# Mean squares by matmuls with a constant tile in a cross-attention kernel, and the inverse root by Ln and Exp on ScalarE

### Which function is being tuned?

```python
def layer_norm(x, gamma, beta):
    mu = jnp.mean(x, axis=-1, keepdims=True)
    var = jnp.mean(jnp.square(x - mu), axis=-1, keepdims=True)
    return (x - mu) * jax.lax.rsqrt(var + EPS) * gamma + beta

text_p = jnp.einsum('bld,dh->blh', H_l, W_text) + b_text
audio_p = jnp.einsum('bsd,dh->bsh', H_a, W_audio) + b_audio
Q = layer_norm(text_p, g1, beta1)
K = layer_norm(audio_p, g2, beta2)
V = audio_p
scores = jnp.einsum('blh,bsh->bls', Q, K) * scale
alpha = jax.nn.softmax(scores, axis=-1)
H_hyper = jnp.einsum('bls,bsh->blh', alpha, V)
H_hyper = jnp.einsum('blh,hk->blk', H_hyper, W_out) + b_out
return layer_norm(H_hyper + H_l, g_out, beta_out)
```

### What does the change do?

The sum of the squares, now left in the last part of the squares tile, is split into a high and a low float32r part. Two matmuls with a 128x128 tile that holds 1/512 everywhere average it over the partitions, and the mean stands on all partitions of PSUM at once. ScalarE takes the inverse root there in place, as exp(-0.5 ln(mean + eps)). The two groups of transposes, the sums along the rows and the powers on GpSimd go. K's mean is taken in the middle of the second part of Q's projection, Q's after the context product. The context product waits for each batch of probabilities separately, and the queues of ScalarE, VectorE and GpSimd are put in another order in places; a table set for ScalarE is named at the start.

```diff
+        mean_of = sb("mean_of", [P, P], F32R)
+        eps = sb("eps", [P, 1])
...
-            def turn_sum(i, to, summed, turned):
-
-                pe.wait_ge(summed, i + 1)
-                transposes(to, [square_sum[:, t * P:(t + 1) * P] for t in range(T)]).then_inc(turned, 1)
-
-            def spread_rs(i, to, rs, rstd, spread):
-
-                pe.wait_ge(rstd, i + 1)
-                transposes(to, [rs[:, t:t + 1].broadcast_to([P, P]) for t in range(T)]).then_inc(spread, 1)
+                for d in range(DT) if part is None else (part, part + 1):
+                    nc.tensor.matmul(wide[h][:], wt_hi[:, d, cols], xT_hi[:, d, :], start=(d == 0), stop=False)
+                    nc.tensor.matmul(wide[h][:], wt_hi[:, d, cols], xT_lo[:, d, :], start=False, stop=False)
+                    done = nc.tensor.matmul(wide[h][:], wt_lo[:, d, cols], xT_hi[:, d, :], start=False, stop=(d == DT - 1))
+                if part != 0:
+                    done.then_inc(q_done, 1)
+
+            def mean_squares(i, to, sq_hi_made, sq_lo_made, var):
+
+                pe.wait_ge(sq_hi_made, i + 1)
+                nc.tensor.matmul(to, mean_of[:], sq_hi[:], start=True, stop=False)
+                pe.wait_ge(sq_lo_made, i + 1)
+                nc.tensor.matmul(to, mean_of[:], sq_lo[:], start=False, stop=True).then_inc(var, 1)
...
                 if d == 0:
                     pe.wait_ge(c_split, T * (j + 1))
-                    pe.wait_ge(pT_split, NB * j + batches[-1] + 1)
...
                 for b in batches:
+                    if d == 0:
+                        pe.wait_ge(pT_split, NB * j + b + 1)
...
                 project_q(i, 0)
-                turn_sum(i, turn[0], k_summed, k_sum_turned)
-                project_q(i, 1)
-                spread_rs(i, turn[0], k_rs, k_rstd, k_rs_spread)
+                project_q(i, 1, 0)
+                mean_squares(i, turn[0][:], k_sq_hi, k_sq_lo, k_var)
+                project_q(i, 1, 2)
...
-                turn_sum(i, turn[1], q_summed, q_sum_turned)
                 if first:
                     fold_weights(1)
                 else:
                     pe.wait_ge(k_normed, HT * (i + 1))
                     probs_context(j, 2)
+                mean_squares(i, turn[1][:], q_sq_hi, q_sq_lo, q_var)
+                if not first:
 
                     pe.wait_ge(q_centred, HT * i + 2)
                     output_part(j, 0, 0)
                     output_part(j, 0, 1)
                     output_part(j, 1, 0)
-                spread_rs(i, turn[1], q_rs, q_rstd, q_rs_spread)
...
+            def rstd_of(i, of, var, log, rstd):
+
+                act.wait_ge(var, i + 1)
+                nc.scalar.activation(of[:], of[:], ACT.Ln, bias=eps[:]).then_inc(log, 1)
+                act.wait_ge(log, i + 1)
+                nc.scalar.activation(of[:], of[:], ACT.Exp, scale=-0.5).then_inc(rstd, 1)
...
+            nc.scalar.preload_act_table_set("natural_log_exp_and_others")
+            act.wait_ge(ident_made, 3)
+            nc.scalar.mul(mean_of[:], ones, 1.0 / H).then_inc(mean_of_made, 1)
...
-                q_centre(i, 0)
                 if late:
                     y_norm(i - 2, odd, 0)
+                q_centre(i, 0)
+                rstd_of(i, turn[0], k_var, k_log, k_rstd)
                 q_centre(i, 1)
                 if not first:
                     pT_high(j, 0)
                 k_high(i, 0)
                 k_high(i, 1)
-                k_high(i, 2)
                 if not first:
                     pT_high(j, 1)
                 q_centre(i, 2)
+                k_high(i, 2)
+                q_centre(i, 3)
                 k_high(i, 3)
-                q_centre(i, 3)
...
+                rstd_of(i, turn[1], q_var, q_log, q_rstd)
                 if late:
                     y_norm(i - 2, odd, 1)
-                if not last:
-                    xT_high(i + 1)
                 q_high(i, 0)
                 q_high(i, 1)
                 if not last:
-                    xT_minus(i + 1)
+                    xT_high(i + 1)
                 q_high(i, 2)
                 q_high(i, 3)
                 if first:
                     wao_high(2)
-                c_high(i)
-                if late:
-                    y_norm(i - 2, odd, 2)
                 if not last:
                     cT_high(i + 1, 0)
                     cT_high(i + 1, 1)
                     cT_high(i + 1, 2)
+                    xT_minus(i + 1)
+                c_high(i)
                 if late:
+                    y_norm(i - 2, odd, 2)
                     y_norm(i - 2, odd, 3)
                 exponentials(i, 0)
...
-            def sum_rows(i, of, turned, ssq, made):
-                dve.wait_ge(turned, i + 1)
-                nc.vector.reduce_sum(ssq[:], of[:].rearrange("p (t f) -> p t f", t=T), AX_X).then_inc(made, 1)
+            def split_sum(i, var_before, before, summed, hi_made, lo_made):
+
+                wait(dve, var_before, before)
+                dve.wait_ge(summed, i + 1)
+                nc.vector.tensor_copy(sq_hi[:], squares[:, 3, :]).then_inc(hi_made, 1)
+                dve.wait_ge(hi_made, i + 1)
+                low(sq_lo[:], squares[:, 3, :], sq_hi[:]).then_inc(lo_made, 1)
...
-                sum_squares(i, k_squared, k_added, k_summed, q_sum_turned, i)
-                sum_rows(i, turn[0], k_sum_turned, k_ssq, k_ssq_made)
+                sum_squares(i, k_squared, k_added, k_summed)
+                split_sum(i, q_var, i, k_summed, k_sq_hi, k_sq_lo)
                 k_norm(i, 0)
                 k_norm(i, 1)
                 if not first:
                     pT_low(j, 0)
                 k_norm(i, 2)
                 k_low(i, 0)
+                if not first:
+                    pT_low(j, 1)
                 k_norm(i, 3)
-                if not first:
-                    pT_low(j, 1)
+                add_square(i, q_paired, q_squared, q_added)
                 k_low(i, 1)
+                sum_squares(i, q_squared, q_added, q_summed)
+                split_sum(i, k_var, i + 1, q_summed, q_sq_hi, q_sq_lo)
+                if not first:
+                    pc_low(j, 0)
+                    pc_low(j, 1)
                 k_low(i, 2)
-                add_square(i, q_paired, q_squared, q_added)
-                sum_squares(i, q_squared, q_added, q_summed, k_sum_turned, i + 1)
-                if not first:
-                    pc_low(j, 0)
+                if not first:
+                    pc_low(j, 2)
                 k_low(i, 3)
-                sum_rows(i, turn[1], q_sum_turned, q_ssq, q_ssq_made)
-                if not first:
-                    pc_low(j, 1)
-                    pc_low(j, 2)
...
-            def row_rstd(i, ssq_made, ssq, ve, rs, var, rstd):
-
-                wait_apart(pool, ssq_made, i + 1)
-                nc.gpsimd.tensor_scalar(ve[:], ssq[:], 1.0 / H, EPS, ALU.mult, ALU.add).then_inc(var, 1)
-                pool.wait_ge(var, i + 1)
-                nc.gpsimd.tensor_tensor(rs[:], ve[:], neg_half[:], ALU.pow).then_inc(rstd, 1)
...
                 if late:
                     scales(i - 2, 0)
-                row_rstd(i, k_ssq_made, k_ssq, k_ve, k_rs, k_var, k_rstd)
                 if late:
                     scales(i - 2, 2)
-                pair_squares(i, q_squared, q_paired)
-                if not first:
-                    bias_x(j, 1 - odd)
                 if late:
                     finish_y(i - 2, odd, 0)
-                row_rstd(i, q_ssq_made, q_ssq, q_ve, q_rs, q_var, q_rstd)
+                pair_squares(i, q_squared, q_paired)
+                if not first:
+                    bias_x(j, 1 - odd)
```

More of the change, by code:

```diff
@@ L43, in cross_attention_kernel @@
         neg_half, neg_one = sb("neg_half", [P, T]), sb("neg_one", [P, 1])
-        ones = sb("ones", [P, P])
+        mean_of = sb("mean_of", [P, P], F32R)
+        eps = sb("eps", [P, 1])
         wt_hi, wt_lo = sb("wt_hi", [P, DT, H], F32R), sb("wt_lo", [P, DT, H], F32R)
@@ L68, in cross_attention_kernel @@
         k_cols, q_cols = sb("k_cols", [P, HT, T * P]), sb("q_cols", [P, HT, T * P])
-        squares, square_sum = sb("squares", [P, HT, T * P]), sb("square_sum", [P, T * P])
+        squares = sb("squares", [P, HT, T * P])
+        sq_hi, sq_lo = sb("sq_hi", [P, T * P], F32R), sb("sq_lo", [P, T * P], F32R)
         kT_hi, kT_lo = sb("kT_hi", [P, HT, T * P], F32R), sb("kT_lo", [P, HT, T * P], F32R)
@@ L75, in cross_attention_kernel @@
         pcT_hi, pcT_lo = sb("pcT_hi", [P, CT, T * P], F32R), sb("pcT_lo", [P, CT, T * P], F32R)
-        k_ssq, q_ssq = sb("k_ssq", [P, T]), sb("q_ssq", [P, T])
-        k_ve, q_ve = sb("k_ve", [P, T]), sb("q_ve", [P, T])
-        k_rs, q_rs = sb("k_rs", [P, T]), sb("q_rs", [P, T])
         y_bn, y_mv = sb("y_bn", [P, T, 6]), sb("y_mv", [P, T, 2])
@@ L83, in cross_attention_kernel @@
         row_sum, row_inv = sb("row_sum", [P, T]), sb("row_inv", [P, T])
+        ones = probs[:, 0, 0:P]
         wide = [bank(f"wide{t}") for t in range(T)]
```

(87 more changed lines are left out.)

### What did one profiled run look like?

One profiled execution on the slowest core, in us unless ns is written; L12 is line 12 of the kernel. 1 busy time (PEld: TensorE's weight loads), 2 busy tenths in 40 slices (PEclk: granted clock), 3 DMA queues, 4 the chain that ended last, 5 costly groups with the idle time before them and its releaser, 6 DMA issues.

```text
span 1382.1 us, 23386 instructions
## 1 busy us (share of the span) xinstructions
PE 1330.3 (96%) x7344; PEld 1134.5 (82%) x7344; DVE 983.2 (71%) x1467; ACT 942.1 (68%) x1515; POOL 834.4 (60%) x903
## 2 busy tenths in 40 slices
PE   5999999999999999999999999999999999999982
PEld 4788888888888888888888888888888888888872
DVE  4566767876776876776786776787676787777673
ACT  4666676777676777676777667777767677767651
POOL 2234675655675655666665666565667565566564
PEclk9999999999999999999999999999999999999996
DMA  8354655565755566665556565557575556565433
GB/s 266 85 143 124 191 164 137 146 184 167 190 175 130 149 176 178 178 181 158 125 169 187 169 194 157 129 155 190 167 190 168 126 154 181 171 186 175 130 81 102
DMA packets 77268, 222.07 MB, mean 161 GB/s; under 512 B 9920, under 2 KB 9920, under 8 KB 69056
## 3 DMA queue, kind: packets, MB, share of 16 engines
q1 hardware_dynamic: 55744, 154.70, 31.5%
q0 software_dynamic: 21504, 67.11, 26.2%
HBM read 121.12 MB, written 33.55 MB: 112 GB/s over the span
## 4 chain that ended last, share of the span: by engine, by line
PE 79%; DVE 10%; issue 4%; ACT 4%; DMA 1%; POOL 1%; SPq 1%; DVEq 0%; ACTq 0%; POOLq 0%
PE wide L246 11%; PE wide L244 11%; PE wide L245 11%; PE score L244 7%; PE score L246 6%; PE score L245 6%; PE wide L317 6%; PE wide L319 6%; PE wide L318 6%; DVE kT_lo L639 5%; PE turn L251 3%; DVE k_cols L633 2%; DVE pT_lo L594 2%; ACT kT_hi L473 2%; PE turn L246 1%
## 5 line engine op out<-in xcount | busy, mean ns | idle before, releaser
L244 PE MATMUL wide<-xT_hi,wt_hi 128*128 128x512 f32 x512 | 210.8, 412 | 8.3 <-DMA xT_lo<-xT_in 8.3
L246 PE MATMUL wide<-xT_hi,wt_lo 128*128 128x512 f32 x512 | 202.6, 396 | 0.0
L245 PE MATMUL wide<-xT_lo,wt_hi 128*128 128x512 f32 x512 | 202.6, 396 | 0.0
L874 POOL TENSOR_TENSOR y_rows<-y_rows,go_row 128x512 f32<-128x512 f32 x124 | 188.1, 1517 | 12.1 <-ACT y_rows L483 12.1
L860 POOL TENSOR_TENSOR c_lo<-c_kept,c_hi 128x384 fp32r<-128x384 f32 x128 | 155.1, 1237 | 40.9 <-ACT c_hi L437 40.9
L876 POOL TENSOR_TENSOR y_rows<-y_rows,betao_row 128x512 f32<-128x512 f32 x124 | 170.5, 1375 | 9.7
L458 ACT ACTIVATE squares<-wide,bac_col 128x512 f32<-128x512 f32 x128 | 88.2, 689 | 109.3 <-PE wide L246 109.3
L458 ACT ACTIVATE squares<-wide,btc_col 128x512 f32<-128x512 f32 x128 | 87.6, 684 | 103.3 <-PE wide L246 103.3
L317 PE MATMUL wide<-wao_hi,pcT_hi 128*128 128x512 f32 x384 | 154.8, 403 | 2.5 <-DVE pcT_lo L594 2.5
L244 PE MATMUL wide<-cT_hi,wa_hi 128*128 128x512 f32 x384 | 152.8, 398 | 0.6 <-DVE cT_lo L594 0.6
L246 PE MATMUL wide<-cT_hi,wa_lo 128*128 128x512 f32 x384 | 152.6, 397 | 0.0
(11 more groups left out here) (110 smaller groups left out, 3499.5 us busy)
## 6 DMA issues: line engine op xcount, KB each, us to landing
xT_in<-in_xT SPq DMA_DIRECT2D x32, 1024.0 KB, 9.5
xT_lo<-xT_in POOLq DMA_DIRECT2D x32, 1024.0 KB, 7.0
y_rows<-in_x_rows SPq DMA_DIRECT2D x128, 256.0 KB, 4.4
y_rows<-bao_row POOLq DMA_DIRECT2D x32, 1024.0 KB, 8.5
out<-y_rows SPq DMA_DIRECT2D x128, 256.0 KB, 2.3
cT_in<-in_cT SPq DMA_DIRECT2D x32, 768.0 KB, 7.9
c_kept<-in_c_rows SPq DMA_DIRECT2D x32, 768.0 KB, 6.8
q_cols<-in_L_xattn_W_text SPq DMA_DIRECT2D x1, 1024.0 KB, 5.6
```

What stands on the lines that cost most here:

```text
L244: nc.tensor.matmul(to, a_hi, b_hi, start=(m == 0), stop=False)
L245: nc.tensor.matmul(to, a_hi, b_lo, start=False, stop=False)
L246: done = nc.tensor.matmul(to, a_lo, b_hi, start=False, stop=(m == n - 1))
L874: nc.gpsimd.tensor_tensor(rows, rows, go_row[:], ALU.mult).then_inc(y_scaled, 1)
```

### How fast was the old version?

| | before |
|---|---|
| time, median of 3 runs | 1384.13 us (1383.27 to 1384.76) |
| profiled execution | 1384.02 us, span 1382.1 us |
| TensorE matmul busy | 1330.3 us, 96% of the span |
| VectorE busy | 983.2 us, 71% |
| ScalarE busy | 942.1 us, 68% |
| GpSimd busy | 834.4 us, 60% |
| granted TensorE clock | 0.989 of full speed |

### Faster or slower?

New time over old: 0.9694, so faster.

| | before | after |
|---|---|---|
| time, median of 4 runs each | 1384.11 us (1383.27 to 1384.76) | 1341.53 us (1341.29 to 1342.26) |
| ratio, 95% interval | | 0.9694 [0.9677, 0.9710] |
| profiled span | 1382.1 us | 1339.8 us |

The kernel became 42.6 us faster. Two lines from the page of the kernel after: each engine's busy us with its share of the span and its instructions, and the chain that ended last by engine.

What follows compares the result with a forecast made beforehand. The prediction took TensorE to bound the kernel. Gains of 0.84 and 0.44 us make 1.28 us a step, about 40 us in 31 steps; 1384 - 40 + 6 = 1350 us, range 1335 to 1372.

Steps and rivals of the forecast that it cites:

- TensorE's own work: On TensorE, four transpose groups go and four 128x512 matmuls come in: 1.76 us out, 0.92 in, 0.84 us less a step.
- The wait ahead of the context product: TensorE starts the context product after 0.67 us instead of 0.23, held by pT_lo; 0.44 us counted as gained.
- What I expected to be given back: On K's path to its mean, GpSimd's pairing of squares may arrive late: 0.2 us a step, 6 us in all.
- ScalarE: ScalarE takes four more passes, priced at 0.68 us each, 2.7 us a step, and has waits to put them in.
- The other side: Logarithm and exponential share no table with the squares: four 1.28 us loads a step, about 1410 us; chance of slower 0.07.

### Why was the prediction right in the time and wrong in two of its terms?

**What set the result.** TensorE is the bound, and the 42.6 us are 1.37 us a step over 31 steps: 0.84 us of TensorE's own work and 0.53 us of a wait ahead of the context product, for the tile pT_lo (the low part of the transposed probabilities, made on VectorE). With GpSimd's scaling of finished output rows moved alone in the kernel before, that wait was gone and a step fell from 41.11 to 40.57 us; from there to the 39.74 us of the changed kernel are 0.83 us. The forecast was 1350 us; measured were 1341.53 us, inside the range of 1335 to 1372. It was 8.5 us too high, by a wait put some 3 us too small and an allowance of 6 us that was not needed.

**TensorE's own work: right.** The forecast took out four groups of transposes at 0.44 us and put in four 512-column matmuls at 0.23 us, 0.84 us less a step. That such a difference counts in full was measured: with each pair of mean matmuls made twice, four more matmuls a step, the kernel took 1371.69 us, 30.2 us more, where 32 x 4 x 0.23 is 29.4 us.

**The wait ahead of the context product: it fell away as forecast, was put too small, and its cause was not seen.** The forecast counted the late start, 0.67 - 0.23 = 0.44 us; the first matmul after the wait was slow as well (the next one started 0.22 us after it instead of 0.12), so the wait had cost 0.53 us, 3 us more over the kernel. And it credited the new order on VectorE, which makes pT_lo sooner, and the separate wait for each of the two batches of probabilities. The separate wait alone, in the kernel before, took 1378.92 us: only 5.2 us gained, since TensorE then stood before the turning of Q's sum of squares, which VectorE still made late. With GpSimd's scaling of finished output rows moved away from kT_lo (the low part of the normalised K, also made on VectorE), alone and with every other order as before, the kernel took 1369.63 us: 14.5 us gained, and kT_lo's maximum fell from 2712 to 747 ns. The line that shows it was in the timeline before: one kT_lo of 2.70 us among others near 0.74 us, with two GpSimd passes beside it, just ahead of the late pT_lo. So GpSimd's passes made pT_lo late, and the same diff, in its last lines, moved them out of the way, which the forecast did not weigh: that its term came out is in part luck. Whether pT_lo's new place on VectorE with the split wait would have been enough without that move was not run. The rows leave it open: a stretch of 1.96 us (2.70 - 0.74) stands against about 1.3 us of room, from the end of pT_lo at 679.80 us to the start of the context product at 681.07 us, and 0.42 us of idle time on VectorE.

On this the Trainium skill, "SBUF — State Buffer", section "Who interferes with whom", says that a VectorE instruction with two SBUF inputs contends with a GpSimd instruction that reads SBUF, and that one with at most one SBUF input, outside the two-port modes, does not. By that rule kT_lo, which reads k_cols and kT_hi, is exposed, and pT_lo, whose other input is in PSUM, is not. The trace agrees: pT_lo took 0.67 us at 701.42 us while GpSimd's second pass (700.36 to 701.99 us) ran.

**What I expected to be given back: did not come.** The forecast allowed 6 us for the path from K's squares to their mean, because GpSimd, which adds one pair of the four parts of squares, might do so late. It is later: before its own addition of squares VectorE now stands for 117.8 us, 112.5 of them ended by GpSimd, where before it stood 65.6 us, ended by ScalarE. But this is the low part of the split sum in one step of the changed kernel, and the matmul that uses it:

```profile
670.90 0.70 DVE L609 TENSOR_TENSOR sq_lo<-squares,sq_hi 128x512 fp32r<-128x512 f32 x1
672.99 0.39 PE L283 MATMUL turn<-sq_lo,mean_of 128*128 128x512 f32 x1
```

It is ready at 671.60 us and used at 672.99 us, so 1.4 us are left, and no wait of TensorE in the whole run names it. That is as much as the six matmuls of Q's projection hold (6 x 0.23) that the change put ahead of the mean.

**ScalarE: right.** Logarithm and exponential took 0.67 and 0.58 us, 2 x 1.25 = 2.5 us a step where the forecast had 2.7, and fitted into its waits. **The other side did not occur.** It was that the two functions would not share a table with the squares, and ScalarE would load tables four times a step: the whole run has one table load of 1.28 us, as before. The Trainium skill, "ScalarE: Activation LUTs", section "Table sets: the hidden batching unit", lists one set that holds both functions; the trace agrees, with one load for 64 pairs.

**The new arithmetic lost part of its gain in the old order.** The new arithmetic with the old order of the queues of ScalarE, VectorE and GpSimd took 1367.22 us, 17.2 us less than before, where TensorE's saving alone would be 0.84 x 31 = 26 us. The wait for pT_lo was still there (9.9 us in 31 times), and a new one of 0.30 us a step came ahead of the second output product, for pcT_lo, the low part of the context product's result. In that queue pcT_lo stands behind the two new split passes (0.43 and 0.69 us) and, earlier, behind the kT_lo that GpSimd's passes stretch; which of them made it late was not told apart. The new order is worth 25.7 us on top (1367.22 to 1341.53), about the wait of before (0.53 us a step) and this one (0.30), 25.7 us in 31 steps. How much of that is due to each single move was not tried.

### What carries over to other kernels?

Where one engine is busy without a break, price a change by the time between the starts of its neighbouring instructions, and count a wait with the slower start after it. When a wait ends at another engine's instruction, look in that engine's queue for an instruction that took longer than its siblings, and at what ran beside it, before moving the order: the early release alone only moved the wait by one group here. Work that is added to a queue with little room needs its place chosen with it; with the queues in the old order the new arithmetic brought 17 us, of the 26 us that it takes off TensorE's own time.

### What did the runs show of the hardware that I had not expected?

GpSimd passes over rows in SBUF stretched a VectorE instruction with two SBUF inputs from 0.74 to 2.7 us, by more than one GpSimd pass lasts undisturbed (1.30 us), and became longer themselves (1.78 and 1.63 us). The issue of the accumulating transfer on GpSimd did not do that. With the rows moved away, alone, it lay beside a kT_lo of 0.75 us:

```profile
691.32 1.31 POOL L867 DMA_DIRECT2D y_rows<-bao_row  x1
691.84 0.75 DVE L639 SCALAR_TENSOR_TENSOR kT_lo<-k_cols,beta_col,kT_hi 128x512 fp32r<-128x512 f32 x1
```

And four 128x128 transposes of float32 held TensorE for 0.44 us, nearly as long as two float32r matmuls of 512 columns (0.46 us). So the average over partitions by a constant tile, which stands on all of them at once, costs about as much as turning the sum, and the turning back of the root (another 0.44 us) is saved.
